# A graph network's edge loop: the group bases turned on TensorE, and P split in the first steps

## The chip, the cores and the metric

One core of a Trainium2 chip runs the whole kernel. The metric is the device time of one execution in microseconds. Times are the median of several runs; one further execution was profiled.

## The reference

For 103,125 edges, sorted by `dst`, over 3,125 nodes with 128 features (`row` is `src`, `col` is `dst`):

```python
radial = gaussian_smearing(distances)            # 50 values per edge
edge_features = concatenate([x[row], x[col], radial], -1)
h = silu(edge_features @ Wm1 + bm1)
h = silu(h @ Wm2 + bm2)
messages = h @ Wm3 + bm3
out = segment_sum(messages, col, num_segments=x.shape[0])
u = silu(concatenate([x, out], -1) @ Wu1 + bu1)
u = silu((u @ Wu2 + bu2) @ Wi1 + bi1)
return layernorm(x + u @ Wi2 + bi2)
```

## The kernel before

**Tiling.** Edges are cut into 101 groups of 1,024, and each group into two half-tiles of 512 edges, so that there are 202 half-tiles (`h`). Because `dst` is sorted, the destinations of a group lie in a window of 64 nodes that begins at the group's *base*, its smallest `dst`. A flag `sorted_i` says whether that holds for all groups; for these inputs it does, and the fast branch runs.

**What is computed once.** P = x @ Wm1[0:128] and Q = x @ Wm1[128:256] are made for all nodes in seven chunks of 512 nodes (`NCH` = 7) and stored in DRAM as `p_rows` and `q_rows`. Per edge, P's row is then fetched by source, and Q's window is loaded once for a group.

**The edge loop.** For each half-tile, GpSimd issues four indirect DMAs of 128 rows each from `p_rows` into one of eight slots of `rows` (L546). In one of every eight half-tiles of the main loop (`k == 1`, `HOT_HALF`) only two are issued, and the other two tiles are made on TensorE as a product of P with a one-hot matrix `src_hot` of the sources. For exactness P is split there in two parts, `p_high` and `p_low` (P - p_high), and both are multiplied (L720). For half-tiles 0 to 3 rows of x itself are gathered, before P exists, and multiplied by `w1a` (L690). The product with `left` (L708) adds the radial part (`feat`) and Q's window. A tanh on ScalarE (L970) and a multiply on VectorE (L1279) make the silu; the second layer (L726, L729) is followed by the same pair (L980, L1295); the product with the one-hot `hot` (L743) sums into the window.

**The order.** Every engine's program is written out by hand in order, with semaphores. Step `h` of VectorE writes the index (L1182) that lets GpSimd gather half-tile `h + 8`. ScalarE's step `h` makes squares and exponentials (L923, L929) of half-tile `h + 2` from `near`, whose upper half holds the `dst` numbers relative to the base (`rel_rows`), broadcast from DRAM. SP issues the loads and stores, in program order; a wait on SP holds all that stands behind it.

**The prologue.** TensorE turns x (L602, copied by ScalarE into `xt` at L890) and makes the P chunks (L611, copied by VectorE with `copy_p`, L1107); SP stores each chunk (L428, `store_rows`). VectorE reduces the smallest and largest `dst` of each group (L1094 to L1102), TensorE sums the flag over partitions (L626), and VectorE makes the bases as one number on each of 101 partitions. The engines read a base from one row of one partition, so SP stores the column to `base_row` in DRAM and loads it back as the row `base_sb`:

```python
for c in range(NCH):
    store_rows(c, p_done, p_out, p_rows, p_stored)
    if c == 1:
        sp.wait_ge(base_done, 1)
        sp.dma_start(base_row.rearrange("a g -> g a"), base_i[0:G, :]).then_inc(base_stored, 16)
        ...
    if c == 3:
        sp.wait_ge(base_stored, 16)
        sp.dma_start(base_sb[:, :], base_row).then_inc(base_loaded, 16)
```

Then come Q (copied by ScalarE at L903), the seven `p_high` copies on ScalarE (L910), squares and exponentials of half-tiles 0 and 1, the gathered rows of x turned (L666, copied at L1005), and the node part of the update, x @ Wu1 (L657), copied by ScalarE with the bias to `z` (L915, `add_bu1`). VectorE meanwhile copies the turned tables (L1145), centres x in four parts (`center_x`, L1173 to L1177) and folds weights. GpSimd waits for all seven P stores before it gathers half-tile 4.

**The end.** After the loop the last chunks of nodes go through the update, the layernorm and out.

## Time and profile before

| | |
|---|---|
| median of three runs | 1023.78 us (1021.09 to 1024.41) |
| profiled execution, its own time | 1026.84 us |
| its span | 1024.9 us |
| TensorE, GpSimd, VectorE, ScalarE busy | 92%, 73%, 69%, 52% |
| granted TensorE clock, mean | 0.962 |

The span runs from the first to the last instruction of the profiled execution. Busy shares are averages over the whole span; register, branch and DMA-issuing instructions of SP are not counted as busy. The indirect DMAs of GpSimd are counted, as GpSimd writes their descriptors itself.

### The profile page before, as it was taken

The numbers are of one execution on the slowest core, as the hardware profiler recorded it, in microseconds if no ns is written. First come the engines' busy times: TensorE is split into PE (matmuls) and PEld (weight loads), VectorE is DVE, ScalarE is ACT, GpSimd is POOL, SyncE is SP. The second block draws the span as 40 slices with busy tenths as digits, with TensorE's granted clock in tenths as the row PEclk, the third lists the DMA queues.
The fourth block names the chain that finished last, engine by engine and source line by source line (L and its number), as shares of the span: only waits on it lengthen the run. The fifth ranks groups of instructions, "written<-read, shape, count | busy, mean of one in ns | idle before, by whom it ended". The sixth has DMA issues, their size and how long they took to land.

```text
span 1024.9 us, 22232 instructions
## 1 busy us (share of the span) xinstructions
PE 939.2 (92%) x6132; PEld 716.8 (70%) x6132; DVE 703.0 (69%) x1737; ACT 527.9 (52%) x882; POOL 749.6 (73%) x784
## 2 busy tenths in 40 slices
PE   6499999999999999999999999999999888887984
PEld 5357777877787777777677687687777555665653
DVE  5668877777787777677677577577777555565554
ACT  2565555555555545555454455445554555464553
POOL 6377777777777777777777777777777777777762
PEclk8799999999999999999999899899999999899896
DMA  9744444444444434444443434434443443344322
GB/s 197 188 116 113 115 116 103 103 115 115 115 111 115 114 95 111 115 109 100 114 115 95 113 93 114 112 91 115 115 114 98 105 111 92 95 109 108 92 66 64
DMA packets 67545, 112.59 MB, mean 110 GB/s; under 512 B 20242, under 2 KB 43299, under 8 KB 67527
## 3 DMA queue, kind: packets, MB, share of 16 engines
q1 hardware_dynamic: 37894, 58.95, 20.9%
q0 software_dynamic: 24576, 50.38, 20.7%
q10 hardware_dynamic: 5056, 3.04, 1.4%
q8 instruction: 8, 0.13, 0.1%
q14 instruction: 11, 0.08, 0.0%
HBM read 106.51 MB, written 5.79 MB: 110 GB/s over the span
## 4 chain that ended last, share of the span: by engine, by line
POOL 39%; PE 35%; issue 14%; DMA 6%; DVE 2%; ACT 1%; POOLq 1%; SPq 0%; DVEq 0%; ACTq 0%
POOL rows L546 39%; PE bank L729 8%; PE bank L708 7%; PE bank L743 6%; PE bank L720 5%; PE bank L703 3%; DMA rows<-p_rows,index 3%; PE bank L726 2%; DMA base_row<-base_i 1%; DMA feat<-in_dst_dram 1%; PE bank L773 1%; DMA near<-rel_rows 1%; PE bank L657 1%; ACT th L970 0%; PE bank L690 0%
## 5 line engine op out<-in xcount | busy, mean ns | idle before, releaser
L546 POOL DMA_INDIRECT rows<-p_rows,index x752 | 727.1, 967 | 242.8 <-issue 218.8
L970 ACT ACTIVATE th<-bank 128x512 f32<-128x512 f32 x202 | 120.4, 596 | 391.7 <-PE bank L708 391.6
L1279 DVE SCALAR_TENSOR_TENSOR h<-th,bank 128x512 f32<-128x512 f32 x202 | 138.3, 685 | 199.0 <-ACT th L970 198.8
L729 PE MATMUL bank<-w2half,h 128*128 128x128 f32 x1612 | 238.9, 292 | 0.0
L729 PEld LDWEIGHTS bank<-w2half,h 128*128 128x128 f32 x1612 | 199.9, 195 | 46.9 <-issue 46.8
L743 PE MATMUL bank<-hot,h 128*128 128x64 f32 x1612 | 211.3, 275 | 0.0
L708 PE MATMUL bank<-feat,left 128*128 128x512 f32 x404 | 210.8, 604 | 0.0
L743 PEld LDWEIGHTS bank<-hot,h 128*128 128x128 f32 x1612 | 200.2, 195 | 0.0
L1295 DVE SCALAR_TENSOR_TENSOR h<-th,bank 128x512 f32<-128x512 f32 x202 | 137.9, 683 | 69.9 <-ACT th L980 62.7
L703 PE MATMUL bank<-ident,rows 128*128 128x128 f32 x752 | 119.6, 280 | 48.5 <-DMA rows<-p_rows,index 48.2
L1259 DVE TENSOR_SCALAR src_hot<-src_b,node 128x256 fp32r<-128x256 f32 x500 | 156.9, 379 | 0.0
L980 ACT ACTIVATE th<-bank 128x512 f32<-128x512 f32 x202 | 120.4, 596 | 53.5 <-PE bank L729 53.0
L923 ACT ACTIVATE feat<-near,offset 128x512 f32<-128x512 f32 x202 | 144.0, 713 | 7.7 <-DMA near<-rel_rows 7.7
L929 ACT ACTIVATE feat<-feat,rate 128x512 f32<-128x512 f32 x202 | 144.1, 714 | 0.1
L720 PE MATMUL bank<-src_hot,p_high 128*128 128x256 f32 x495 | 130.7, 300 | 0.4 <-DVE src_hot L1259 0.4
L703 PEld LDWEIGHTS bank<-ident,rows 128*128 128x128 f32 x752 | 85.1, 144 | 58.2 <-issue 50.0
L726 PEld LDWEIGHTS bank<-b_rhs,ones_bf 3*128 3x128 bf16 x202 | 18.4, 91 | 152.6 <-issue 150.4
L720 PE MATMUL bank<-src_hot,p_low 128*128 128x256 f32 x495 | 122.5, 282 | 0.0
L1194 DVE TENSOR_REDUCE hot_count<-hot 128x64 f32<-128x512 f32 x101 | 105.2, 1042 | 0.0
L720 PEld LDWEIGHTS bank<-src_hot,p_low 128*128 128x128 f32 x495 | 94.7, 191 | 0.0
L720 PEld LDWEIGHTS bank<-src_hot,p_high 128*128 128x128 f32 x495 | 94.2, 190 | 0.5 <-issue 0.5
L726 PE MATMUL bank<-b_rhs,ones_bf 3*128 3x512 bf16 x202 | 78.9, 391 | 0.0
(151 smaller groups left out, 568.5 us busy)
## 6 DMA issues: line engine op xcount, KB each, us to landing
near<-rel_rows SPq DMA_DIRECT2D x101, 256.0 KB
near<-in_edge_weight_dram SPq DMA_DIRECT2D x100, 200.0 KB
rows<-p_rows,index POOLq DMA_INDIRECT x752
left<-q_rows SPq DMA_DIRECT2D x101, 32.0 KB
src_b<-src_rows ACTq DMA_DIRECT2D x20, 128.0 KB
p_rows<-p_out SPq DMA_DIRECT2D x6, 256.0 KB, 4.7
q_rows<-q_out SPq DMA_DIRECT2D x6, 256.0 KB, 4.1
out_dram<-p_out SPq DMA_DIRECT2D x5, 256.0 KB, 2.3
```

The source lines that it names most:

```text
L546: nc.gpsimd.indirect_dma_start(rows[:, s, j, :], None, table, bass.IndirectOffsetOnAxis(ap=index[:, s, j:j + 1], axis=0)).then_inc(gathere ...
L703: nc.tensor.matmul(ps[:, j * TILE:(j + 1) * TILE], rows[:, k, j, :], ident[:, :], is_transpose=True, start=j == 0 and not hot_tile(h, k, c ...
L708: nc.tensor.matmul(ps[:, 0:n], left[:, s, :], feat[:, s, at:at + n], start=False, stop=True, skip_group_check=True).then_inc(pre_done, 1)
L720: mm = nc.tensor.matmul(bank[7][:, HALF - HOT_COLS:HALF], table[:, part * PART + b, :], src_hot[:, part % 2, b, :], start=part == 0 and b ...
L729: mm = nc.tensor.matmul(l2_ps[k][:, j * D:(j + 1) * D], h1[:, k, j * TILE:(j + 1) * TILE], w2half[:, :], start=False, stop=True, skip_grou ...
L743: return nc.tensor.matmul(agg_ps[s][:, 0:WIN], h2_tile, hot[:, s, t, :], start=t == 0, stop=True, skip_group_check=True)
L923: nc.scalar.activation(feat[:, s, at:at + HALF], near[:, s, at:at + HALF], ACT.Square, bias=offset[:, :]).then_inc(square_done, 1)
L929: nc.scalar.activation(feat[:, s, at:at + HALF], feat[:, s, at:at + HALF], ACT.Exp, scale=rate[:, :])\
L970: nc.scalar.activation(th1[:, k % 2, 0:size], pre_bank(h, k, n)[:, 0:size], ACT.Tanh, scale=0.5)\
L1259: m = nc.vector.tensor_scalar(src_hot[:, part % 2, b, :], src_b[:, :], node[:, part * PART + b:part * PART + b + 1], None, ALU.is_equal)
L1279: nc.vector.scalar_tensor_tensor(out=h1[:, k % 2, 0:size], in0=th1[:, k % 2, 0:size], scalar=1.0, in1=pre_bank(h, k, n)[:, 0:size], op0=AL ...
L1295: nc.vector.scalar_tensor_tensor(out=h2[:, (k - 1) % 2, 0:size], in0=th2[:, (k - 1) % 2, 0:size], scalar=1.0, in1=l2_ps[(k - 1) % 2][:, 0: ...
```

## The change

The round trip of the bases through DRAM is replaced: TensorE multiplies the column of bases with the identity into one row of PSUM, and VectorE copies that row into `base_sb`. Around it the prologue's orders change: the `dst_f` store to `rel_rows` follows all P stores; the Q stores come before the `b2_rhs` loads; two P chunks are copied between VectorE's reductions; the cast of `src` is done later on ScalarE; squares and exponentials of half-tiles 0 and 1 come after the `z` copies; the first quarter of `center_x` comes before the tables. The seven `p_high` copies leave the prologue, and five copies of five blocks each stand in steps 0 to 4 of ScalarE, with `split_p` one step later on VectorE. The edge loop itself is the same.

```diff
+            sp.wait_ge(pads_set, 1)
+            sp.dma_start(xn[0:LASTN, NB - 1, :], x[(NB - 1) * P:N, :]).then_inc(x_loaded[2], 16)
             sp.wait_ge(pads_set, 3)
-            sp.dma_start(xn[0:LASTN, NB - 1, :], x[(NB - 1) * P:N, :]).then_inc(x_loaded[2], 16)
...
             for c in range(NCH):
                 store_rows(c, p_done, p_out, p_rows, p_stored)
-                if c == 1:
-                    sp.wait_ge(base_done, 1)
-                    sp.dma_start(base_row.rearrange("a g -> g a"), base_i[0:G, :]).then_inc(base_stored, 16)
-                    sp.wait_ge(rel_done, 1)
-                    sp.dma_start(rel_rows, dst_f[0:GROWS, :]).then_inc(rel_stored, 16)
-                if c == 3:
-                    sp.wait_ge(base_stored, 16)
-                    sp.dma_start(base_sb[:, :], base_row).then_inc(base_loaded, 16)
+            sp.wait_ge(rel_done, 1)
+            sp.dma_start(rel_rows, dst_f[0:GROWS, :]).then_inc(rel_stored, 16)
...
             for g in range(2):
                 load_rel(g, g)
+            for c in range(NCH):
+                store_rows(c, q_done, q_out, q_rows, q_stored)
             sp.wait_ge(b2_loaded, 17)
...
-            for c in range(NCH):
-                store_rows(c, q_done, q_out, q_rows, q_stored)
             sp.wait_ge(src_done, 1)
             sp.dma_start(src_rows, src_f[0:GROWS, :]).then_inc(src_stored, 16)
-            sp.wait_ge(base_loaded, 16)
+            sp.wait_ge(base_turned, 1)
...
+            pe.wait_ge(base_done, 1)
+            nc.tensor.matmul(bank[5][0:1, 0:G], base[0:G, 1:2], ident[0:G, 0:G], start=True, stop=True)\
+                .then_inc(base_ps, 1)
             pe.wait_ge(src_done, 1)
             turn_table(src_f, src_ps, src_col_done)
             pe.wait_ge(w1b_loaded, 16)
-            pe.wait_ge(base_done, 1)
             for c in range(NCH):
+                if c == 1:
+                    pe.wait_ge(base_turned, 1)
                 times_x(c, w1b, bank[4:6], q_ps, q_done)
...
-            act.wait_ge(pads_set, 1)
+            act.wait_ge(pads_set, 2)
...
-                if c == 2:
+                if c == NCH - 2:
                     act.wait_ge(edges_loaded, 32)
...
-            act.wait_ge(p_done, NCH)
-            for c in range(NCH):
-                bs = chunk_blocks[c]
-                nc.scalar.activation(p_high[:, bs.start:bs.stop, :], p_out[:, bs.start:bs.stop, :], ACT.Copy).then_inc(high_done, 1)
...
+                if not loops(h) and h < HOT_PARTS:
+                    bs = slice(h * PART, h * PART + PART)
+                    if h == 0:
+                        act.wait_ge(p_done, NCH)
+                    nc.scalar.activation(p_high[:, bs, :], p_out[:, bs, :], ACT.Copy).then_inc(high_done, 1)
...
-            act.wait_ge(lane_done, 2)
-            for h in (0, 1):
-                squares(h, 0, h)
-                gaussians(h, h)
...
             for c in range(NCH):
                 add_bu1(c)
+            act.wait_ge(lane_done, 2)
+            for h in (0, 1):
+                squares(h, 0, h)
+                gaussians(h, h)
...
             link(nc.vector.tensor_copy(dst_f[0:G, :], dst_i[0:G, :]))
+            copy_p(0)
             nc.vector.tensor_reduce(least[0:G, 0:1], dst_f[0:G, 0:REST], AX.X, ALU.min)
             nc.vector.tensor_reduce(least[0:FULL, 1:2], dst_f[0:FULL, REST:GROUP], AX.X, ALU.min)
+            copy_p(1)
...
-            nc.vector.tensor_copy(base_i[0:G, :], base[0:G, 1:2]).then_inc(base_done, 1)
...
+            dve.wait_ge(base_ps, 1)
+            nc.vector.tensor_copy(base_sb[:, :], bank[5][0:1, 0:G]).then_inc(base_turned, 1)
...
+            dve.wait_ge(weights_loaded, 16 * 16)
+            dve.wait_ge(xt_ps_done, NCH)
+            center_x(0, NB // 4)
             dve.wait_ge(tables_ps, 1)
...
-                dve.wait_ge(high_done, NCH)
+                dve.wait_ge(high_done, part + 1)
...
+                if not loops(h) and 1 <= h <= HOT_PARTS:
+                    split_p(h - 1)
                 if k >= SLOTS - HOT_PARTS and n is None and (loops(h) or h < SLOTS):
                     hot_src(h, r, k - (SLOTS - HOT_PARTS))
-                if not loops(h) and h < HOT_PARTS:
-                    split_p(h)
```

## Rows read from the trace of the kernel before

**Rows 1.** The page: busy time of engines, and the costliest group of GpSimd.

```profile
PE 939.2 (92%) x6132; PEld 716.8 (70%) x6132; DVE 703.0 (69%) x1737; ACT 527.9 (52%) x882; POOL 749.6 (73%) x784
...
L546 POOL DMA_INDIRECT rows<-p_rows,index x752 | 727.1, 967 | 242.8 <-issue 218.8
```

**Rows 2.** Waits of GpSimd: us in total, times, longest us.

```profile
POOL rows L546 <- DMA p_rows<-p_out: 13.4, 1, 13.4
...
POOL rows L546 <- DVE index L1182: 10.5, 33, 0.8
```

**Rows 3.** Timeline of GpSimd: start us, us, what, idle before it.

```profile
25.62 0.94 POOL L546 DMA_INDIRECT rows<-in_x_dram,index  x1 [0.30 <-issue]
40.00 0.94 POOL L546 DMA_INDIRECT rows<-p_rows,index  x1 [13.43 <-DMA p_rows<-p_out]
...
61.13 1.29 POOL L546 DMA_INDIRECT rows<-p_rows,index  x1 [0.78 <-DVE index L1182]
...
68.97 0.94 POOL L546 DMA_INDIRECT rows<-p_rows,index  x1 [0.30 <-issue]
...
995.44 0.94 POOL L546 DMA_INDIRECT rows<-p_rows,index  x1 [0.30 <-issue]
```

**Rows 4.** Timeline of SP's queue, 19 to 51 us: issue start, us.

```profile
19.53 0.24 SPq L435 DMA_DIRECT2D base_row<-base_i  x1
...
32.72 0.24 SPq L440 DMA_DIRECT2D base_sb<-base_row  x1
33.00 3.20 SPq L428 DMA_DIRECT2D p_rows<-p_out  x3
...
37.05 1.19 SPq L422 DMA_DIRECT2D near<-rel_rows  x2
...
40.30 5.30 SPq L428 DMA_DIRECT2D q_rows<-q_out  x7
45.65 0.81 SPq L454 DMA_DIRECT2D src_rows<-src_f  x1
50.06 1.29 SPq L458 DMA_DIRECT2D left<-q_rows  x2
```

**Rows 5.** Issue to landing: the P stores of 21.5 and 22.2; then three stores.

```profile
DMA to landing us min/median/max: 8.7/10.8/13.0
...
rel_rows<-dst_f SPq DMA_DIRECT2D x1, 448.0 KB, 15.0
src_rows<-src_f SPq DMA_DIRECT2D x1, 448.0 KB, 4.9
...
p_rows<-p_out SPq DMA_DIRECT2D x1, 64.0 KB, 3.5
```

**Rows 6.** Timeline of VectorE.

```profile
24.20 0.89 DVE L1107 COPY p_out<-bank 128x512 f32<-128x512 f32 x2 [0.31 <-PE bank L611]
...
33.06 0.95 DVE L1173 TENSOR_TENSOR xn<-xn,bi_all 128x768 f32<-128x768 f32 x1
...
60.12 0.24 DVE L1182 TENSOR_SCALAR index<-src_col 128x4 int32<-128x4 int32 x1
...
65.51 0.16 DVE L1182 TENSOR_SCALAR index<-src_col 128x4 int32<-128x4 int32 x1
```

**Rows 7.** Timeline of ScalarE.

```profile
32.04 3.42 ACT L910 ACTIVATE p_high<-p_out 128x512 fp32r<-128x512 f32 x7
43.12 0.72 ACT L923 ACTIVATE feat<-near,offset 128x512 f32<-128x512 f32 x1 [7.66 <-DMA near<-rel_rows]
```

**Rows 8.** Timeline of TensorE.

```profile
32.56 1.88 PE L657 MATMUL bank<-xt,wu1a 128*128 128x512 f32 x4
47.56 2.08 PE L657 MATMUL bank<-xt,wu1a 128*128 128x512 f32 x2 [13.12 <-ACT z L915]
...
57.82 1.02 PE L708 MATMUL bank<-feat,left 128*128 128x512 f32 x2
```

**Rows 9.** One stretch: busy us of each engine, granted clock, DMA share, GB/s.

```profile
39.00:53.00 14.00, 5.43 (x13) 3.38 (x14) 7.33 (x14) 5.59 (x9) 10.12 (x10) 0.51 0.85 241
```

More of the change, by code:

```diff
@@ L161, in gnn_kernel @@
         base = sb("base", [P, 3])
-        base_i = sb("base_i", [P, 1], I32)
         wide = sb("wide", [P, 2])
@@ L234, in gnn_kernel @@
         rel_stored = sem("rel_stored")
-        base_stored = sem("base_stored")
-        base_loaded = sem("base_loaded")
+        base_ps = sem("base_ps")
+        base_turned = sem("base_turned")
         turn_ps = sem("turn_ps")
@@ L1076, in link @@
                 dve.wait_ge(v_chain, chain[0])
+            nc.vector.memset(xn[:, NB - 1, :], 0.0).then_inc(pads_set, 1)
             nc.vector.memset(dst_i[:, REST:GROUP], FAR).then_inc(pads_set, 1)
@@ L1089, in _, with copy_p @@
             nc.vector.memset(src_f[96:P, :], 0.0).then_inc(spare_rows_set, 1)
+            def copy_p(c):
+                bs = chunk_blocks[c]
+                dve.wait_ge(p_ps, c + 1)
+                nc.vector.tensor_copy(p_out[:, bs.start:bs.stop, :],
+                                      bank[2 + c % 2][:, 0:len(bs) * D].rearrange("p (b d) -> p b d", d=D)).then_inc(p_done, 1)
             dve.wait_ge(dst_loaded, 32)
@@ L1103, in _ @@
                 .then_inc(wide_done, 1)
-            def copy_p(c):
-                bs = chunk_blocks[c]
-                dve.wait_ge(p_ps, c + 1)
-                nc.vector.tensor_copy(p_out[:, bs.start:bs.stop, :],
-                                      bank[2 + c % 2][:, 0:len(bs) * D].rearrange("p (b d) -> p b d", d=D)).then_inc(p_done, 1)
-            for c in range(2):
-                copy_p(c)
             dve.wait_ge(wide_ps, 1)
@@ L1142, in _, with center_wi2, center_x @@
             nc.vector.tensor_copy(b2_part[:, 2, :], b2_left[:, 1, :]).then_inc(b2_loaded, 1)
+            def center_wi2():
+                link(nc.vector.tensor_reduce(wi2_mean[:, :], wi2[:, :], AX.X, ALU.add))
+                link(nc.vector.tensor_scalar(wi2_mean[:, :], wi2_mean[:, :], 0.5 / D, None, ALU.mult))
+                nc.vector.tensor_scalar(wi2c[:, :], wi2[:, :], 0.5, wi2_mean[:, 0:1], ALU.mult, ALU.subtract).then_inc(wi2_done, 1)
+            def center_x(b0, b1):
+                xb = xn[:, b0:b1, :]
+                link(nc.vector.tensor_tensor(xb, xb, bi2_all[:, :].rearrange("p (a d) -> p a d", a=1)
+                                             .broadcast_to([P, b1 - b0, D]), ALU.add))
+                link(nc.vector.tensor_reduce(xb_mean[:, b0:b1], xb, AX.X, ALU.add))
+                link(nc.vector.tensor_scalar(xb_mean[:, b0:b1], xb_mean[:, b0:b1], 1.0 / D, None, ALU.mult))
+                nc.vector.tensor_tensor(xb, xb, xb_mean[:, b0:b1].rearrange("p (b a) -> p b a", a=1)
+                                        .broadcast_to([P, b1 - b0, D]), ALU.subtract).then_inc(xb_done, 1)
+            dve.wait_ge(weights_loaded, 16 * 16)
+            dve.wait_ge(xt_ps_done, NCH)
+            center_x(0, NB // 4)
             dve.wait_ge(tables_ps, 1)
@@ L1317, in _ @@
             center_wi2()
-            for n in range(4):
+            for n in range(1, 4):
                 center_x(NB * n // 4, NB * (n + 1) // 4)
@@ L1323, in _ @@
                     if h == 4:
-                        dve.wait_ge(base_loaded, 16)
+                        dve.wait_ge(base_turned, 1)
                         link(nc.vector.tensor_copy(base_f[:, :], base_sb[:, :]))
```

18 lines of the change are left out of this document (2 added, 16 removed).

## Prediction

> **What bounds the kernel now.** I read the page first. TensorE is busy for 92% of the span and looks like the bound, but GpSimd issues 752 indirect gathers of P rows [rows 1], and in the waits of GpSimd only one is long: 13.4 us before the first of them, for the last stores of P; the wait listed for an index is never over 0.8 us [rows 2]. GpSimd's timeline settles it. The first P gather starts at 40.00 and the last at 995.44, ending at 996.38 [rows 3]. That is 956.4 us for 752 gathers, 1.272 us each, against a mean instruction of 0.967 us plus the constant 0.30 us in front of it [rows 1, 3]. So from 40.00 on GpSimd never rests: the end is (start of the P gathers) + 956.4 + a tail of 28.5 us (1024.9 - 996.4), which the change doesn't touch. TensorE's share is that of an engine which ran ahead and then waits for rows. A change in the first 60 us is worth what it takes off the start of this gather train, if nothing stops the train later.
>
> Two things can stop it. The gathers of half-tiles 4 to 7 (16 of them) need only the stored P; the gather of half-tile 8 needs an index that VectorE writes in its step 0, after the first tanh. Today that index is done at 60.12 + 0.24 = 60.36 [rows 6], and the gather starts at 61.13 after 0.78 us of idle [rows 3]: no slack. The train and step 0 must therefore both move, and the smaller shift counts. The next ones have slack: the index of half-tile 10 is written at 65.51, its gather starts at 68.97, about 3.3 us later [rows 3, 6].
>
> Why is 40.00 so late? SP's queue answers. The store of the bases (L435, 101 single numbers out of 101 partitions) is issued at 19.53. SP then stands in front of the reload at L440 until 32.72, and the last three stores of P, whose data VectorE had finished at 24.20 + 0.89 = 25.09 [rows 6], go out at 33.00 to 36.20 [rows 4]. The first gather starts 3.80 us after that. Behind them in SP's order are the loads of `near` (37.05 to 38.24), the b2 rows (up to 40.30), the Q stores and the store of `src_rows`, up to the first `left` loads at 50.06 [rows 4]. ScalarE waits 7.66 us for `near`, and since its z copies stand behind, TensorE waits 13.12 us [rows 7, 8].
>
> **The change part by part.**
> *Base round trip to DRAM out.* Removed: two small issues on SP and the wait of 13.2 us between them. Added: one small product on TensorE (bound from above by a 512-column product of x, 1.88 / 4 = 0.47 us per matmul, from below by nothing [rows 8]; I take 0.4) and one VectorE copy of one row (bound from above by the 0.24 us of an index write [rows 6]), and TensorE's wait for it before Q chunk 1. VectorE makes that copy right after its last P copy, so the wait should be near nothing; if VectorE were late it would cost its lateness on the Q chunks.
> *P stores.* P is ready at 25.1 today. VectorE's P copies of chunks 0 and 1 now come between the reductions, and the cast of src is no longer in front of a chunk of x on ScalarE, so I take 24.6 (bounds 24.0 and 25.1). Three stores took 3.20 us to issue, 1.07 each [rows 4]; with the earlier ones gone by then, the last issue ends between 25.1 and 26.2, I take 25.6. Plus 3.80 (its own landing is 3.5 [rows 5]) the train starts at 29.4, bounds 28.9 and 30.0. GpSimd itself is free at 25.62 + 0.94 = 26.56 [rows 3], so it is not earlier than 26.9. Shift of the train: 40.0 - 29.5 = 10.5 us.
> *Does the store of single numbers also slow its neighbours?* The P stores issued at 21.5 and 22.2, right behind it, landed after 8.7 and 13.0 us, and `rel_rows` after 15.0, while `src_rows`, the same 448 KB, took 4.9 [rows 5]. So I let the slowness go away with L435. If it doesn't, see rival B.
> The Trainium skill ("DMA: Bandwidth & Descriptors", "Anatomy of one DMA") puts a fixed cost of some 2 us on a DMA plus its bytes over the bandwidth; by that rule 404 bytes would not take 13 us and the slowness would belong to something else in the queues. Its "Specifications" say that transfers under 512 B are done as read-modify-write, which would speak for the single numbers as the cause. By the first the sum would be rival B's, by the second mine; the trace shows 13.2 us but not whose they are.
> *SP after that.* `rel_rows` goes out at 25.6; at 4.9 us, and 0.5 for the P stores in front, it is stored at 31.0. `near` from it 1.2 us: 32.2. The seven Q stores, now ahead of the b2 rows, 5.3: 37.5 (their data is there: ScalarE left the Q copies at 32.04 [rows 7]). b2 rows 2.0 (38.24 to 40.30, with a gap each side): 39.5. `src_rows` 0.81: 40.3. Then the register loads, 50.06 - 46.46 = 3.6: first `left` load at 43.9 instead of 50.06 [rows 4]. Landing as the shortest listed, 3.5: 47.4 [rows 5].
> *TensorE and ScalarE to step 0.* The seven p_high copies (3.42 us [rows 7]) leave the prologue, and squares move behind the z copies, so the 13.12 us of waiting vanish. VectorE does a quarter of centring x (three passes of 0.95 us [rows 6]) before it copies the turned tables, which delays the weight turning to about 32.4. From there I estimate: eight turns of gathered rows and seven updates of x (0.94 us each, two matmuls [rows 8]) with the folding of weights between, to 40.6; ScalarE's z copies to 41.2; two squares and two exponentials at 0.72 us, 2.9 [rows 7]: 44.1; two copies, about 1: 45.1; first product of step 0 at 45.2 and the product with `left` at 46.2, today 57.82 [rows 8]. The `left` load at 47.4 ends last, so that product moves by 10.4 us, and the index of half-tile 8 to 50.0. The train wants it at 29.5 + 20.35 = 49.85. Both arrive together; the gather of half-tile 8 starts at about 50.6 instead of 61.13: 10.5 us.
> *p_high and the split in steps 0 to 5.* Five ScalarE copies of 640 columns: seven of 512 took 3.42 us [rows 7], so about 0.6 to 0.7 us each. ScalarE is full only in steps 0 and 1, so the indices of half-tiles 9 and 10 come up to 0.7 us later against a slack of 3.3: nothing. If the slack were gone the price would be those 0.7 us per step, 3.5 us in all. VectorE's five splits are only one step later.
> *x loads, the reordered memsets.* dst waits for two memsets instead of one, about 0.2 us, on a path (bases) that gains 1 us from VectorE's and TensorE's new order: nothing.
> Sum: 1024.9 - 10.5 = 1014.4 span. The profiled execution took 1026.84, 1.9 beyond its span and 3.1 above the median 1023.78. Against that median: 1013.3.
>
> **The rivals.**
> *A, the forecast: train and step 0 both move by 9 to 12.5 us.* 1011 to 1015. Chance 0.57.
> *C, step 0 becomes the limit.* Each microsecond that it is late against 50.0 is lost one for one. For it: the tie above, a serial SP queue, and TensorE's clock: it idles from 41.5 to 45.2 in my walk, and after its idle time today it ran at 0.51 from 39 to 53, a matmul pair of the x update taking 2.08 us where four matmuls took 1.88 before [rows 8, 9]. Two products at half speed cost 2 us, a late `rel_rows` another 1 to 2. Gain 6 to 9: 1015 to 1018. Chance 0.22.
> *B, the slowness stays with the P stores.* If writes issued between 20 and 26 land only when the disturbance ends, at some 36, the train starts at about 36: gain 4, 1020. Against it: `src_rows` and the Q stores show no such thing. Chance 0.12.
> *D, the other side: the store of `rel_rows` is the slow one itself.* SP waits for it before `near`, the Q stores and all that follows. At 15.0 us it lands at 40.6 instead of 31.0 and the first `left` load goes out at 53.5: product at 57.0, gain 0.8, 1023, no change. From a landing of 15.8 us it costs; at 20 us it is 4 us slower, 1028. Landing that late is seen nowhere. Chance 0.09, a third of it slower.
> That the change doesn't do what it says is not to be expected: nothing else reads the row in DRAM.
>
> **How the numbers follow.** About 0.3% (3.1 us) is what a measurement can tell from no change. A, C and B are all faster by more than that: 0.91. D gives 0.06 for no change and 0.03 for slower. The range takes A from its early bound less the spread of the runs (1010) through C to the near side of B (1019), leaving out about 2 in 10.
>
> **What the changed profile would show.** The first P gather near 29.5 and no GpSimd idle over 0.8 us after it; span less that start still 985 us. The last P store landing in 3 to 5 us. `rel_rows` landing in about 5 us. TensorE's 13.12 us wait gone, first product with `left` near 47. If GpSimd shows a wait for the index at half-tile 8, it is C; if the P stores land after 8 us or more, B; if SP's `near` load goes out after 38, D. I am wrong if GpSimd shows several waits, or if its mean gather is not 0.97 us.

## The result, and the profile after

The changed kernel takes 1014.11 us (median of 7 runs, 1011.6 to 1019.53) against 1024.17 for the kernel before in the same comparisons (7 runs, 1021.09 to 1028.05). The ratio is 0.9898, 95% interval 0.9878 to 0.9919: about 1% faster, 10.1 us by the medians. The forecast was 1013.3.

The profiled execution of the changed kernel took 1011.6 us and was the lowest of its seven; the profiled one of before, at 1026.84, was among the highest. The two traces therefore differ by more than the medians do: 1024.9 to 1009.5, 15.4 us of span. First the page of the kernel after, the rows that answer to [rows 1].

```profile
span 1009.5 us, 22233 instructions
...
PE 932.7 (92%) x6134; PEld 708.7 (70%) x6134; DVE 703.7 (70%) x1737; ACT 527.3 (52%) x880; POOL 747.1 (74%) x784
...
L539 POOL DMA_INDIRECT rows<-p_rows,index x752 | 724.6, 964 | 230.7 <-issue 219.4
```

The busy times of the engines have hardly moved. What moved is the place of one group, the 752 gathers. Next the timeline of GpSimd after (start, duration, idle ahead of it in brackets), which answers to [rows 3].

```profile
28.27 1.43 POOL L539 DMA_INDIRECT rows<-p_rows,index  x1 [1.86 <-DMA p_rows<-p_out]
...
49.98 0.94 POOL L539 DMA_INDIRECT rows<-p_rows,index  x1 [0.30 <-issue]
...
980.82 0.94 POOL L539 DMA_INDIRECT rows<-p_rows,index  x1 [0.30 <-issue]
```

The first gather of P starts at 28.27 instead of 40.00, with 1.86 us of idle instead of 13.43; the row at 49.98 is the gather of half-tile 8, with no idle but the constant 0.30; the last gather ends at 981.76. So the span after is 28.27 + 953.5 + 27.7, and that of before 40.00 + 956.4 + 28.5. Of the 15.4 us, 11.7 come from the start of the train, 2.9 from its length and 0.8 from the tail. The start is the change's work. The other two are not; the length is taken up below, the 0.8 us of the tail stay unexplained.

SP's queue after shows where the start comes from; it answers to [rows 4].

```profile
16.86 6.26 SPq L427 DMA_DIRECT2D p_rows<-p_out  x7
23.16 1.10 SPq L433 DMA_DIRECT2D rel_rows<-dst_f  x1
...
29.21 1.20 SPq L421 DMA_DIRECT2D near<-rel_rows  x2
30.45 6.62 SPq L427 DMA_DIRECT2D q_rows<-q_out  x7
...
42.47 1.28 SPq L451 DMA_DIRECT2D left<-q_rows  x2
```

All seven stores of P go out in one run and end at 23.12; nothing stands in front of the last three. The loads and stores behind them come earlier by 6.5 to 9.9 us, up to the `left` loads at 42.47 (50.06 before). The path into step 0 is read from the three computing engines, one fence each: VectorE, ScalarE, TensorE. They answer to [rows 6, 7, 8].

```profile
21.36 0.89 DVE L1091 COPY p_out<-bank 128x512 f32<-128x512 f32 x2 [0.31 <-PE bank L604]
22.17 0.24 DVE L1120 CAST base_sb<-bank 1x101 int32<-1x101 f32 x1
...
47.92 0.16 DVE L1182 TENSOR_SCALAR index<-src_col 128x4 int32<-128x4 int32 x1
```

```profile
38.52 0.72 ACT L915 ACTIVATE feat<-near,offset 128x512 f32<-128x512 f32 x1
```

```profile
21.65 0.33 PE L621 MATMUL bank<-ident,base 101*1 101x101 f32 x2
...
42.38 2.07 PE L687 MATMUL bank<-xg,w1a 128*128 128x512 f32 x2 [3.64 <-ACT xg L998]
44.61 2.04 PE L705 MATMUL bank<-feat,left 128*128 128x512 f32 x2
```

The turn of the bases costs 0.33 us on TensorE and 0.24 on VectorE (22.17), right behind the last P copies. ScalarE's squares no longer wait for `near`; TensorE's wait of 13.12 us is gone (one of 3.64 us, for the copied rows of x, stands at 42.38). The product with `left` comes at 44.61 instead of 57.82, the index of half-tile 8 is done at 47.92 + 0.16 = 48.08 instead of 60.36, 1.9 us ahead of its gather. The index of half-tile 10, at 54.30, is about 3.2 us ahead of the gather.

### The profile page after: what moved, and what is told of

It is laid out like the page before. It is cut to its first block, busy times and chain, and to the rows that moved or that the text cites. A ratio compares the mean times of both kernels' runs of the same rounds, so it can differ in the third digit from the quotient of the medians.

```text
span 1009.5 us, 22233 instructions
## 1 busy us (share of the span) xinstructions
PE 932.7 (92%) x6134; PEld 708.7 (70%) x6134; DVE 703.7 (70%) x1737; ACT 527.3 (52%) x880; POOL 747.1 (74%) x784
## 4 chain that ended last, share of the span: by engine, by line
POOL 45%; PE 29%; issue 16%; DMA 4%; DVE 2%; SPq 1%; ACT 1%; POOLq 1%; DVEq 0%; ACTq 0%
POOL rows L539 45%; PE bank L726 7%; PE bank L705 6%; PE bank L740 5%; PE bank L717 5%; PE bank L700 3%; DMA rows<-p_rows,index 2%; PE bank L723 2%; DMA xn<-in_x_dram 1%; SPq L427 1%; DMA rel_rows<-dst_f 1%; PE bank L770 1%; PE bank L604 0%; DVE src_hot L1259 0%; PE bank L687 0%
## 5 line engine op out<-in xcount | busy, mean ns | idle before, releaser
L539 POOL DMA_INDIRECT rows<-p_rows,index x752 | 724.6, 964 | 230.7 <-issue 219.4
L1279 DVE SCALAR_TENSOR_TENSOR h<-th,bank 128x512 f32<-128x512 f32 x202 | 138.3, 685 | 197.5 <-ACT th L962 197.5
L726 PE MATMUL bank<-w2half,h 128*128 128x128 f32 x1612 | 236.5, 290 | 0.0
L726 PEld LDWEIGHTS bank<-w2half,h 128*128 128x128 f32 x1612 | 197.8, 193 | 46.9 <-issue 46.7
L740 PE MATMUL bank<-hot,h 128*128 128x64 f32 x1612 | 209.2, 273 | 0.0
L740 PEld LDWEIGHTS bank<-hot,h 128*128 128x128 f32 x1612 | 197.9, 193 | 0.0
L1259 DVE TENSOR_SCALAR src_hot<-src_b,node 128x256 fp32r<-128x256 f32 x500 | 154.7, 374 | 0.0
L921 ACT ACTIVATE feat<-feat,rate 128x512 f32<-128x512 f32 x202 | 144.1, 713 | 0.1
L1194 DVE TENSOR_REDUCE hot_count<-hot 128x64 f32<-128x512 f32 x101 | 105.3, 1043 | 0.0
```

What stands on the lines that cost most here:

```text
L539: nc.gpsimd.indirect_dma_start(rows[:, s, j, :], None, table, bass.IndirectOffsetOnAxis(ap=index[:, s, j:j + 1], axis=0)).then_inc(gathere ...
L726: mm = nc.tensor.matmul(l2_ps[k][:, j * D:(j + 1) * D], h1[:, k, j * TILE:(j + 1) * TILE], w2half[:, :], start=False, stop=True, skip_grou ...
L740: return nc.tensor.matmul(agg_ps[s][:, 0:WIN], h2_tile, hot[:, s, t, :], start=t == 0, stop=True, skip_group_check=True)
L921: nc.scalar.activation(feat[:, s, at:at + HALF], feat[:, s, at:at + HALF], ACT.Exp, scale=rate[:, :])\
L1259: m = nc.vector.tensor_scalar(src_hot[:, part % 2, b, :], src_b[:, :], node[:, part * PART + b:part * PART + b + 1], None, ALU.is_equal)
L1279: nc.vector.scalar_tensor_tensor(out=h1[:, k % 2, 0:size], in0=th1[:, k % 2, 0:size], scalar=1.0, in1=pre_bank(h, k, n)[:, 0:size], op0=AL ...
```

## The experiments

Each kernel was run beside the kernel before, and a ratio is to the runs of that same comparison. "Start" is the first gather of P, "length" the time from there to the end of the last gather, and "long" the number of P gathers above 1.0 us, all from the one profiled execution of each kernel.

| kernel | start | length | long | median us | ratio (95%) |
|---|---|---|---|---|---|
| before | 40.00 | 956.4 | 62 | 1024.17 | 1 |
| after | 28.27 | 953.5 | 46 | 1014.11 | 0.9898 (0.9878 to 0.9919) |
| after, once more | 29.02 | 953.5 | 45 | 1012.71 | 0.9875 (0.9858 to 0.9891) |
| turn only | 29.61 | 959.3 | 77 | 1017.1 | 0.9937 (0.9913 to 0.9961) |
| trip back | 39.71 | 950.5 | 32 | 1020.35 | 0.9964 (0.9948 to 0.998) |
| store unwaited | 38.88 | 952.1 | 45 | 1021.41 | 0.9974 (0.9956 to 0.9993) |
| store as one row | 28.21 | 951.6 | 37 | 1012.24 | 0.9882 (0.9862 to 0.9901) |
| store spread | 28.46 | 955.2 | 50 | 1014.39 | 0.9898 (0.9881 to 0.9914) |
| before, spread | 30.77 | 954.2 | 48 | 1019.57 | 0.9958 (0.9941 to 0.9974) |
| high in prologue | 30.00 | 954.4 | 45 | 1011.69 | 0.9884 (0.9857 to 0.9911) |
| train late | 33.76 | 952.0 | 46 | 1016.26 | 0.9909 (0.9878 to 0.994) |
| step 0 late | 28.14 | 959.4 | 54 | 1016.34 | 0.9895 (0.9866 to 0.9923) |
| no low part | 27.82 | 948.1 | 34 | 1008.4 | 0.9842 (0.9808 to 0.9875) |
| hot with one input | 29.58 | 946.4 | 21 | 1006.18 | 0.9789 (0.9764 to 0.9815) |

The same changed kernel gave 0.9898 and 0.9875 in two comparisons, so a difference of some 2 us between kernels of different comparisons says little.

### Which part of the change gives the gain

**Turn only.** The kernel before with nothing but the turn of the bases by a matmul; the store of `rel_rows` stays behind P store 1, the P split stays in the prologue, TensorE, VectorE and ScalarE keep their orders.

```diff
                 if c == 1:
-                    sp.wait_ge(base_done, 1)
-                    sp.dma_start(base_row.rearrange("a g -> g a"), base_i[0:G, :]).then_inc(base_stored, 16)
                     sp.wait_ge(rel_done, 1)
...
-                if c == 3:
-                    sp.wait_ge(base_stored, 16)
-                    sp.dma_start(base_sb[:, :], base_row).then_inc(base_loaded, 16)
...
+            nc.tensor.matmul(bank[5][0:1, 0:G], base[0:G, 1:2], ident[0:G, 0:G], start=True, stop=True)\
+                .then_inc(base_ps, 1)
...
+            nc.vector.tensor_copy(base_sb[:, :], bank[5][0:1, 0:G]).then_inc(base_turned, 1)
```

> The kernel before with only the bases turned on TensorE; every other order as before. Train theory (the end is the start of GpSimd's P gathers plus some 955 us plus a tail of 28): the P stores go out as P is ready, the train starts near 29.5, but step 0 stays behind p_high, squares and z copies on ScalarE, so the product with left comes near 51 and the index of half-tile 8 near 53.5, where the train wants it at 49.9. GpSimd idles some 3 to 4 us there and the time falls by about 7 us of the 10. Rival (the round trip is the whole gain and step 0 is never the limit): the whole 10 us, no GpSimd idle at half-tile 8.

Measured: 1017.1 us, 3 to 4.4 us above the kernel after. Its costliest group of GpSimd (busy, mean ns, idle ahead of it and what ended that):

```profile
L539 POOL DMA_INDIRECT rows<-p_rows,index x752 | 730.4, 971 | 232.5 <-issue 215.8 <-DVE index L1181 13.1 <-DMA p_rows<-p_out 3.6
```

And its timeline at the start and at half-tile 8:

```profile
29.61 0.94 POOL L539 DMA_INDIRECT rows<-p_rows,index  x1 [3.60 <-DMA p_rows<-p_out]
...
51.98 0.95 POOL L539 DMA_INDIRECT rows<-p_rows,index  x1 [0.30 <-issue]
```

The turn alone brings the train to 29.61, 10.4 of the 11.7 us. Step 0 keeps up without any of the new orders: the index is done at 50.37 and the gather finds it there. The expected gain of about 7 us came out, but not by the expected way, as the 3 to 4 us of idle at half-tile 8 are absent. What separates this kernel's profile from that of the kernel after is mostly the length of the train (959.3, mean gather 0.971 us, 77 long ones), not its start.

**Trip back.** The kernel after with the trip through memory put back, and no turn.

```diff
                 store_rows(c, p_done, p_out, p_rows, p_stored)
+                if c == 1:
+                    sp.wait_ge(col_done, 1)
+                    sp.dma_start(base_row.rearrange("a g -> g a"), base_i[0:G, :]).then_inc(base_stored, 16)
+                if c == 3:
+                    sp.wait_ge(base_stored, 16)
+                    sp.dma_start(base_sb[:, :], base_row).then_inc(base_loaded, 16)
```

> The changed kernel with the round trip of the bases through DRAM put back, issued after P store 1 and reloaded after P store 3; every new order kept. Train theory: the train starts near 40 again and the time is that of the kernel before (within 3 us). Rival (the new orders of the prologue bring a good part themselves): 3 to 6 us faster than the kernel before.

Measured: 1020.35 us, start at 39.71, as before the change. The group again:

```profile
L550 POOL DMA_INDIRECT rows<-p_rows,index x752 | 720.8, 958 | 243.0 <-issue 216.1 <-DVE index L1188 13.7 <-DMA p_rows<-p_out 13.2
```

The timeline at the same two places:

```profile
39.71 0.94 POOL L550 DMA_INDIRECT rows<-p_rows,index  x1 [13.18 <-DMA p_rows<-p_out]
...
60.59 0.95 POOL L550 DMA_INDIRECT rows<-p_rows,index  x1 [1.22 <-DVE index L1188]
```

The wait of 13 us is back whole. The new orders don't move the start: it belongs to the trip alone. Yet this kernel is 3.7 us faster than the one before by the ratio (0.9948 to 0.998, so clear of noise), which is more than the 3 us expected and where the rival had it. In time the two parts do add up: 0.9937 for the turn alone and 0.9964 for the orders alone, measured in the same comparison, multiply to 0.990, the ratio of the kernel after. So about two thirds of the gain are the turn's, through the start, and about one third is the orders'. In the one profile here that third shows as a shorter train (950.5); why the orders should shorten it, no run shows.

**High in prologue.** The kernel after with the seven copies of p_high back in ScalarE's prologue.

```diff
+            act.wait_ge(p_done, NCH)
+            for c in range(NCH):
+                bs = chunk_blocks[c]
+                nc.scalar.activation(p_high[:, bs.start:bs.stop, :], p_out[:, bs.start:bs.stop, :], ACT.Copy).then_inc(high_done, 1)
...
-                    nc.scalar.activation(p_high[:, bs, :], p_out[:, bs, :], ACT.Copy).then_inc(high_done, 1)
```

> The changed kernel with the seven p_high copies back in the prologue of ScalarE, ahead of the turned x rows; all else kept. Train theory: ScalarE is 3.4 us later, but step 0 waits for the left load until 44.5 and the index had 1.9 us of slack at half-tile 8, so GpSimd idles by 0 to 2 us and the time rises by 0 to 2 us. Rival (every microsecond of ScalarE in the prologue is on the path): 3.4 us slower than the changed kernel.

Measured: 1011.69 us. In its trace the copies take 3.42 us from 32.63 on, and GpSimd idles at half-tile 8:

```profile
52.86 0.94 POOL L539 DMA_INDIRECT rows<-p_rows,index  x1 [1.39 <-DVE index L1182]
```

That is 1.1 us more idle than the constant 0.30, and neither the median nor the ratio (0.9884) shows it. Moving the split of P is worth nothing that can be measured here.

### Was it the wait, or the store itself?

**Store unwaited.** The kernel after, with the turn, plus the old store of the bases behind P store 1. Nobody waits for it before the end of the kernel.

```diff
                 store_rows(c, p_done, p_out, p_rows, p_stored)
+                if c == 1:
+                    sp.wait_ge(col_done, 1)
+                    sp.dma_start(base_row.rearrange("a g -> g a"), base_i[0:G, :]).then_inc(base_stored, 16)
```

> The changed kernel with the store of 101 single numbers to DRAM put back in its old place, but nothing waits for it before the end. Theory that this store slows its neighbours: the P stores behind it land after 8 us or more, the train starts at 33 to 37 and the time rises by 5 to 8 us against the changed kernel. Rival (only SP's wait was paid, the slow landings belonged to something else): train at 28 to 29, no change in time.

Measured: 1021.41 us, 7 to 9 us above the kernel after. The timeline of SP's queue and of GpSimd:

```profile
18.42 0.79 SPq L439 DMA_DIRECT2D base_row<-base_i  x1
19.25 11.72 SPq L432 DMA_DIRECT2D p_rows<-p_out  x5
...
38.88 1.47 POOL L548 DMA_INDIRECT rows<-p_rows,index  x1 [12.88 <-DMA p_rows<-p_out]
```

The last P store, in the view of the DMA issues (KB, us from issue to landing):

```profile
p_rows<-p_out SPq DMA_DIRECT2D x1, 64.0 KB, 14.1
```

No instruction waits for this store, and the train still starts at 38.88, later than either theory had it. Five P stores take 11.72 us to issue and the last one 14.1 us to land. The wait at L440 was only how the cost showed in the kernel before: the 101 numbers hold up everything issued after them. Two more kernels ask what about the store does it.

**Store as one row, store spread.** The same place and the same semaphores; first 404 bytes out of one partition, then again 101 single numbers of 4 bytes out of 101 partitions, but to addresses 512 bytes apart (the tensor has rows of D numbers and the store writes their first).

```diff
-                    sp.dma_start(base_row.rearrange("a g -> g a"), base_i[0:G, :]).then_inc(base_stored, 16)
+                    sp.dma_start(base_row, b2_row[:, 0:G].bitcast(I32)).then_inc(base_stored, 16)
```

```diff
-        base_row = nc.dram_tensor("base_row", (1, G), I32).ap()
+        base_row = nc.dram_tensor("base_row", (G, D), I32).ap()
...
-                    sp.dma_start(base_row.rearrange("a g -> g a"), base_i[0:G, :]).then_inc(base_stored, 16)
+                    sp.dma_start(base_row[:, 0:1], base_i[0:G, :], allow_slow_non_contiguous=True).then_inc(base_stored, 16)
```

> As the run with the unwaited store of single numbers, but the 404 bytes stored at that place come out of one partition as one contiguous row. Theory (the 101 single writes are what disturbs): P stores land in 3 to 5 us, train at 28 to 30, the time of the changed kernel. Rival (any small store at this moment does it): train near 39 and 1021 us.

> As the run with the unwaited store of 101 single numbers, but they go to DRAM addresses 512 bytes apart instead of side by side in 404 bytes. Theory (writes of 4 bytes into the same short stretch hinder one another): the disturbance is gone or below 3 us, train at 28 to 31. Rival (101 writes of 4 bytes are slow wherever they go): train at 37 to 40 as with the store side by side.

Measured: 1012.24 and 1014.39 us, both level with the kernel after. The timelines of SP's queue and of GpSimd with the one row, then with the spread store, then the landing of the latter's last P store:

```profile
19.33 3.97 SPq L432 DMA_DIRECT2D p_rows<-p_out  x5
...
28.21 1.68 POOL L549 DMA_INDIRECT rows<-p_rows,index  x1 [1.84 <-DMA p_rows<-p_out]
```

```profile
19.49 5.24 SPq L432 DMA_DIRECT2D p_rows<-p_out  x5
...
28.46 0.94 POOL L548 DMA_INDIRECT rows<-p_rows,index  x1 [2.03 <-DMA p_rows<-p_out]
```

```profile
p_rows<-p_out SPq DMA_DIRECT2D x1, 64.0 KB, 3.6
```

The same 101 writes of 4 bytes out of the same partitions do no harm when they don't lie side by side: five P stores issue in 5.24 us instead of 11.72, the last lands in 3.6 instead of 14.1, the train starts 10.4 us earlier. The queue of SP's transfers counts the same 37,892 packets in both kernels, 102 more than in the kernel after, so the store is cut into equally many pieces. Between 24 and 30 us the core moves 101 GB/s with the store side by side and 281 GB/s with the spread one. So it is neither the number of the pieces nor their size, but many of them next to each other in memory. What in the memory or the queues makes them slow there, no run shows.

**Before, spread.** If that is right, the kernel before gains most of the change from two lines, with its round trip kept.

```diff
-        base_row = nc.dram_tensor("base_row", (1, G), I32).ap()
+        base_row = nc.dram_tensor("base_row", (G, D), I32).ap()
...
-                    sp.dma_start(base_row.rearrange("a g -> g a"), base_i[0:G, :]).then_inc(base_stored, 16)
+                    sp.dma_start(base_row[:, 0:1], base_i[0:G, :], allow_slow_non_contiguous=True).then_inc(base_stored, 16)
...
-                    sp.dma_start(base_sb[:, :], base_row).then_inc(base_loaded, 16)
+                    sp.dma_start(base_sb[:, :], base_row[:, 0:1].rearrange("g a -> a g"), allow_slow_non_contiguous=True).then_inc(base_loaded, 16)
```

> The kernel before with one thing changed: the 101 bases are stored to DRAM 512 bytes apart and loaded back from there; the round trip, SP's wait for it and all orders stay. Theory (most of the 13 us was the hindrance of 4-byte writes side by side): the store lands in 3 to 6 us, SP's wait at the reload falls below 2 us, the train starts at 29 to 32 and the time falls by 6 to 9 us, about as with the turn on TensorE alone (1017). Rival (a round trip through DRAM costs its 13 us by itself): train near 40, no change.

Measured: 1019.57 us, 4.4 below the kernel before in that comparison (10 runs, 1014.86 to 1021.36). The timeline of SP's queue and of GpSimd:

```profile
18.52 0.75 SPq L435 DMA_DIRECT2D base_row<-base_i  x1
23.64 0.74 SPq L440 DMA_DIRECT2D base_sb<-base_row  x1
...
30.77 0.95 POOL L546 DMA_INDIRECT rows<-p_rows,index  x1 [4.64 <-DMA p_rows<-p_out]
...
53.30 1.36 POOL L546 DMA_INDIRECT rows<-p_rows,index  x1 [1.05 <-DVE index L1182]
```

From the issue of the store to that of the reload it is 5.1 us instead of 13.2, SP's wait in front of the reload falls from 9.5 to 0.5 us in its waits, and the train starts at 30.77, 9.2 us earlier. That the slow store held the start is shown. The median moved by less than half of the 9.2, below the 6 to 9 us expected. The profiled execution was the fastest of the ten (1014.86), so its length of 954.2 need not be that of the others; what their trains look like isn't known.

### What a late train or a late step 0 costs

**Train late.** Eight memsets on GpSimd in front of the first gather of P, into a slot of `rows` that isn't in use yet.

```diff
             pool.wait_ge(p_stored, 16 * NCH)
+            for n in range(8):
+                nc.gpsimd.memset(rows[:, 4, :, :], 0.0).then_inc(filler, 1)
+                pool.wait_ge(filler, n + 1)
```

> The changed kernel with eight memsets of one slot of rows on GpSimd between the last P store's landing and the first P gather, about 6 us. Train theory: the train starts 6 us later, near 34.5, never idles at half-tile 8 (the index is early), and the whole time rises by the same 6 us. Rival (TensorE, busy for 92%, is the bound and GpSimd has play): less than 2 us.

Its timeline of GpSimd:

```profile
28.34 4.60 POOL L548 MEMSET rows<- 128x512 f32 x8 [2.09 <-DMA p_rows<-p_out]
33.76 0.95 POOL L540 DMA_INDIRECT rows<-p_rows,index  x1 [0.82 <-POOL rows L548]
```

**Step 0 late.** Twenty small stores on SP in front of the `left` loads.

```diff
             sp.dma_start(src_rows, src_f[0:GROWS, :]).then_inc(src_stored, 16)
+            for n in range(20):
+                sp.dma_start(spare[n:n + 1, :], b2_row[:, :]).then_inc(spare_done, 16)
```

> The changed kernel with twenty more stores of one 512-byte row on SP ahead of the first left loads, about 6 us. Train theory with the rule that the smaller shift counts: first left load near 48, index of half-tile 8 near 54, GpSimd idles there by about 4 us (6 less the 1.9 of slack) and the time rises by 4 us; the train still starts at 28 to 30. Rival (the loop catches up again, since TensorE later runs ahead of the gathers): no rise.

Its timeline of SP's queue and of GpSimd:

```profile
38.80 6.29 SPq L451 DMA_DIRECT2D spare<-b_row  x20
47.88 1.29 SPq L455 DMA_DIRECT2D left<-q_rows  x2
...
54.58 0.94 POOL L544 DMA_INDIRECT rows<-p_rows,index  x1 [4.95 <-DVE index L1187]
```

Measured: 1016.26 and 1016.34 us. The spans are 3.4 to 6.1 us above those of the two profiles of the kernel after, near the price put in. In the first the start is 4.7 to 5.5 us later. In the second the index of half-tile 8 is done at 53.79, 5.7 us later, and the gather starts 0.8 us behind it; of the 1.9 us between index and gather in the kernel after, 1.1 were therefore slack, and 5.7 - 1.1 = 4.6 is the idle time beyond the constant (4.95 - 0.30). The medians are only 2.2 to 3.6 us above those of the kernel after (1014.11 and 1012.71), and by the ratios it is less: 1.1 to 3.5 us for the first, between nothing and 2.0 for the second. The direction agrees with "start plus train plus tail", and rival C's wait can be made to appear; that each microsecond counts in full, as expected of both (6 and 4 us), shows in the spans of single executions and not in the medians.

### Where the length of the train comes from

**No low part.** The products with p_low are left out, so the one-hot loop does half of its P products: 495 matmuls fewer, and the result lacks the low part of P.

```diff
-                    for table in (p_high, p_low):
+                    for table in (p_high,):
```

> The changed kernel without the products with p_low (25 of the 50 products of each one-hot sum left out, so the sum has P's high part only). They cost TensorE some 3 us per eight steps, 57 us in all. Train theory: TensorE's busy time falls by that order and the time stays within 3 us. Rival (TensorE bound up to 315 us, where the chain of waits runs through it): 20 us or more faster.

Busy times of the engines on its page:

```profile
PE 899.6 (90%) x5639; PEld 660.9 (66%) x5639; DVE 697.8 (70%) x1737; ACT 527.6 (53%) x880; POOL 741.3 (74%) x784
```

Measured: 1008.4 us. TensorE is busy for 33 us less than in the kernel after, and the time falls by 3 to 6, where at most 3 were expected. The 33 are less than the 57 us expected. Part of the gap may be that the granted clock was lower in this execution (0.949 against 0.974) and products that stayed took longer (those with `left` 632 ns against 608). Were TensorE the bound, as its 92% suggest, the fall would be near the 33. What fell is the length of the train, 953.5 to 948.1, with 34 long gathers instead of 46: the two go together, though this kernel alone doesn't say why.

**Hot with one input.** The long gathers suggested a cause (last section): they start while VectorE makes the one-hot matrix from two inputs in SBUF. Here that one instruction of 512 columns becomes eight of 64 columns, each with one tensor input and a scalar per partition.

```diff
-                nc.vector.tensor_tensor(hot[:, s, :, :],
...
-                                        ALU.is_equal).then_inc(hot_ready, 1)
+                for t in range(GT):
+                    one = nc.vector.tensor_scalar(hot[:, s, t, :], win[:, :],
+                                                  rel_col[:, bass.ds(g, 1), t:t + 1].rearrange("p a t -> p (a t)"),
+                                                  None, ALU.is_equal)
+                one.then_inc(hot_ready, 1)
```

> The changed kernel with the one-hot of destinations made by eight VectorE instructions of 64 columns with one tensor input and a scalar, in place of one instruction of 512 columns with two tensor inputs in SBUF. In the traces a gather that starts during such a two-input instruction lasts until that one's end plus 0.83 us. Theory (they share something, and this makes the train's length vary from 950 to 959 us): fewer than 25 gathers over 1.0 us instead of 46, a train of 942 to 947 us, and a time 6 to 11 us below the changed kernel. Rival (coincidence of phase, or VectorE's extra 0.4 us per group matter more): no change or slower.

Its page, busy times and the group of the gathers:

```profile
PE 930.9 (93%) x6134; PEld 708.5 (71%) x6134; DVE 770.6 (77%) x2444; ACT 526.4 (52%) x880; POOL 740.0 (74%) x784
...
L539 POOL DMA_INDIRECT rows<-p_rows,index x752 | 717.6, 954 | 232.1 <-issue 217.3 <-DVE index L1182 11.6 <-DMA p_rows<-p_out 3.3
```

The new instructions among the groups by tile, with min/median/max ns and the time of the first and last:

```profile
L1188 DVE TENSOR_SCALAR hot<-win,rel_col x808: 239/250/501, 48.0 to 979.5; 128x64 f32<-128x64 f32 x162
```

Measured: 1006.18 us (5 runs, 1002.75 to 1006.5), ratio 0.9789. This is the fastest of all the kernels run: 21 us below the kernel before in its own comparison. Across comparisons it is 6.5 to 8 us below the kernel after by the medians, 9 to 11 by the ratios (0.9875 and 0.9898, whose intervals don't touch this one). VectorE does 67 us more work and the kernel is faster, because the work holds up GpSimd less: the mean gather falls from 0.964 to 0.954 us, the train from 953.5 to 946.4. The edit changes two things at once, the inputs of the instruction and its length (0.69 us before, 0.25 us for each of the eight), and no run parts them. The short ones still hold up some gathers a little: by the trace 22 of the 108 that start during one of them take more than 0.96 us, but only one more than 1.0.

**After, once more.** No edit; it ran beside the two kernels with the other stores.

> The changed kernel itself once more, as it is, for a second profile and times beside those of the same call. Train theory: the train starts at 28 to 30 with no idle at half-tile 8 over 1.4 us. Its length need not be 953.5 us again: 950 to 957 is expected, with the number of gathers over 1.0 us; the time is 1010 to 1017 us and the ratio to the kernel before 0.987 to 0.991.

1012.71 us; start 29.02, length 953.5. The start of one kernel varies by 0.75 us between two executions.

## Why the prediction held, point by point

*The reading of the bound* held: GpSimd's train sets the end, TensorE's 92% don't. "No low part" shows it by taking 33 us from TensorE for 3 to 6 us of time. "Train late" points the same way, but its 4.7 to 5.5 us in front of the train cost only 2.2 to 3.6 by the medians.

*The base trip* held in its effect. The 13.2 us that the prediction calls a wait run from the issue of the store to that of the reload; SP issued `rel_rows` and two P stores in between, and its waits list 9.5 us at L440. All of it is gone, turn and copy cost 0.33 and 0.24 us (0.4 and under 0.24 were forecast), and they lie beside other work.

*The P stores* came earlier than worked out. P was finished at 21.36 + 0.89 = 22.25, not 24.6, since TensorE did the chunks faster than I allowed: its granted clock from 16 to 22 us is 0.88, and was 0.50 before (the rows of stretches below, that of before first). What raised it, no run shows, and the sum had no term for it. Against that, from the end of the last store's issue (23.12) to the first gather it was 5.16 us, not the 3.80 of [rows 3, 4]. The errors partly cancel: 28.27 and 29.02 against 29.5.

*Whether the single numbers slow their neighbours* (rival B) was the step with the least evidence, and it was right: "store unwaited" keeps the store and drops only the wait, and keeps 10 of the 11.7 us. Its mechanism goes further than [rows 5] did, since the disturbance also slows SP's issues (11.72 us for five). The Trainium skill ("DMA: Bandwidth & Descriptors", "Specifications") says that transfers below 512 bytes are done as read-modify-write. The traces agree that small writes can be dear, but both the store side by side and the spread one write 4 bytes at a time, and only the first one costs: 38.88 against 28.46. The other rule of the Trainium skill that the prediction cites ("DMA: Bandwidth & Descriptors", "Anatomy of one DMA"), a fixed cost plus bytes over bandwidth, stands there for DMAs that GpSimd issues, and this store was SP's. By that rule the slowness would have belonged to something else, and the runs show that it was the store's.

*SP after that* was 1.4 us earlier in all: `rel_rows` landed in 6.0 us, not 4.9, but was issued at 23.16, so `near` went out at 29.21 (31.0 forecast); the Q stores took 6.62 us instead of 5.3; `left` went out at 42.47 (43.9) and landed in 2.0 us instead of 3.5. Rival D's late `rel_rows` didn't happen. The landing of `rel_rows` in the view of the DMA issues, that of `left` in the chain, and three stretches (busy us of PE, PEld, DVE, ACT and POOL, granted clock, DMA share, GB/s), one of the kernel before, then two of the kernel after, the last of which answers to [rows 9]:

```profile
rel_rows<-dst_f SPq DMA_DIRECT2D x1, 448.0 KB, 6.0
```

```profile
42.47 2.00 DMA left<-q_rows
```

```profile
16.00:22.00 6.00, 5.46 (x26) 5.50 (x27) 3.34 (x9) 2.14 (x3) 4.48 (x6) 0.50 0.72 187
```

```profile
16.00:22.00 6.00, 6.00 (x47) 5.61 (x47) 4.04 (x12) 2.67 (x5) 4.50 (x5) 0.88 0.91 244
39.00:53.00 14.00, 10.46 (x26) 4.40 (x27) 7.06 (x16) 9.41 (x17) 10.65 (x12) 0.76 0.53 148
```

*Step 0* had 1.1 us of slack against the train, where I had a tie: product with `left` at 44.61 instead of 47.4, index at 48.08 instead of 50.0. The clock that rival C feared did fall, behind 3.64 us without work. The pair of products at 42.38 took 2.07 us, twice the 1.02 of [rows 8] (1.2 GHz), and lay beside the `left` load that ended at 44.47. The product with `left` behind it took 2.04 us, also at half speed, and that 1.0 us is on the path: from its start to the index it is 3.5 us instead of the 2.5 of before. The earlier `left` load covered this cost. "High in prologue" shows how near rival C was, as 3.42 us of copies are enough for a wait of 1.39.

*p_high and the split*: forecast as nothing, measured as nothing (1011.69 against 1012.71 and 1014.11).

*The length of the train* is the term that was mis-sized. I took 956.4 us as given and wrote that the span less the start would still be 985 us. It is 981.2 in the kernel after, and among the kernels that do all of the work the length lies between 946.4 and 959.3, the waiting of "step 0 late" left out. The mean gather, 0.964 us, was within the 0.97 that I had asked for; the 752 of them make 2.5 us of the difference (727.1 to 724.6). That the median came out right with this constant is in part luck, because the profiled 15.4 us shrink to 10.1 between medians; it doesn't prove the constant. In the profile pair 11.7 + 2.9 + 0.8 us are seen; how the 10.1 of the medians divide isn't known, since only one execution of each kernel has a trace. The same limit leaves open why "turn only" and "before, spread", the two kernels with the old orders, have medians 3 to 7 us above the kernel after with a train that starts only 0.6 to 2.5 us later; it is the orders' third of the gain once more.

## What to carry to other kernels

Find the engine whose instructions follow each other with a constant gap from some point to the end, whatever its busy share, and ask what sets the start of that train and what stretches its members; the busiest engine can be a follower. A store of single numbers side by side is not cheap for being small: look at what is issued behind it, and turn the column on TensorE, write it as one row or spread it. When GpSimd bounds, count which VectorE instructions with two SBUF inputs run beside it, since more and shorter instructions with one input can be the faster kernel. And test the parts of a change apart by time as well as by trace: here the orders moved no start and still brought a third of the gain.

## What was not expected of the hardware

A gather of P takes 0.94 us with 0.30 in front, or longer: in the kernel after 46 of 752 exceed 1.0 us. The long ones show a pattern. The timeline of GpSimd and of VectorE, each with a long gather beside a sum of two tensors (34.99), an ordinary one (284.72) and a long one beside the one-hot instruction (285.97):

```profile
34.99 1.50 POOL L539 DMA_INDIRECT rows<-p_rows,index  x1 [0.30 <-issue]
...
284.72 0.94 POOL L539 DMA_INDIRECT rows<-p_rows,index  x1 [0.30 <-issue]
285.97 1.42 POOL L539 DMA_INDIRECT rows<-p_rows,index  x1 [0.30 <-issue]
```

```profile
34.73 0.95 DVE L1149 TENSOR_TENSOR xn<-xn,bi_all 128x768 f32<-128x768 f32 x1
...
284.46 0.69 DVE L1279 SCALAR_TENSOR_TENSOR h<-th,bank 128x512 f32<-128x512 f32 x1 [0.66 <-ACT th L962]
285.89 0.68 DVE L1187 TENSOR_TENSOR hot<-win,rel_col 128x512 f32<-128x512 f32 x1
```

The gather at 285.97 starts 0.08 us into an instruction that reads `win` and `rel_col`, both in SBUF, and ends 0.82 us after it (286.57 to 287.39). The one at 34.99 ends 0.81 us after the sum of `xn` and `bi_all` does (35.68 to 36.49). The gather at 284.72 starts 0.26 us into an instruction whose second input is in PSUM and takes 0.94 us. Over the whole kernel 32 of 127 gathers that overlap L1187 are long, and 2 of 241 that overlap L1279. By what runs when a gather starts the picture is sharper: of 52 that start during L1187, 36 take more than 0.96 us and end 0.81 to 0.83 us after it; the others start in its last 0.12 us or at its very beginning. So a gather that starts in the midst of such an instruction lasts until that one's end and some 0.8 us more. A long VectorE instruction alone doesn't do it: of 81 gathers that start during L1194, a reduction with one SBUF input, none is long. The view by tile has its min/median/max ns:

```profile
L1194 DVE TENSOR_REDUCE hot_count<-hot x101: 1002/1026/1084, 51.8 to 988.0; 128x64 f32<-128x512 f32 x101
```

Nor is one input always harmless: 6 of 107 gathers that start during L1259, which has one tensor input in SBUF and a scalar, are long and also end 0.81 us after it or a little later; with "hot with one input" it is 15 of 112, most of the long ones that remain. The Trainium skill ("GPSIMD Engine Reference", "1. Specifications") says that GpSimd shares its SBUF interfaces with VectorE and contends with VectorE instructions that have two SBUF inputs; the traces agree, with 1.42 against 0.94 us. "Hot with one input" makes 6.5 us or more of it, though it also shortened the instructions.

From 144.1 to 356.9 us the long gathers of the kernel after come back every 35.5 us, and less regularly later, so whether a gather meets the one-hot instruction depends on how the two rhythms stand to each other. That fits the lengths from 950.5 to 959.3 us of kernels whose loops are the same instructions, and it would let a shift of a few us in the prologue change the length by as much; the last step is argued, not shown.

The other surprise is the store: 101 numbers of 4 bytes side by side took 13.2 us, slowed five P stores' issues from 5.24 to 11.72 us and their landing from 3.6 to 14.1 us; as one row, or 512 bytes apart, they did none of this.
